# Another order of the loads: the first attention's first, feed-forward pieces one by one between the weights

**Trace summary.** One profiled execution on the slowest core, in us unless ns is written; L12 is line 12 of the kernel. 1 busy time (PEld: TensorE's weight loads), 2 busy tenths in 40 slices (PEclk: granted clock), 3 DMA queues, 4 the chain that ended last, 5 costly groups with the idle time before them and its releaser, 6 DMA issues.

```text
span 132.7 us, 1572 instructions; the slowest of 8 cores (129.4 to 132.7 us)
## 1 busy us (share of the span) xinstructions
PE 115.1 (87%) x506; PEld 82.6 (62%) x506; DVE 108.7 (82%) x180; ACT 54.6 (41%) x98; POOL 77.6 (58%) x46
## 2 busy tenths in 40 slices
PE   6669999969599971999999999529999997998991
PEld 7655647823588841344798899425435446887991
DVE  0521796799996599997999999999998999999931
ACT  4001307801554632246632091647615454373530
POOL 1005145698452999199749956195999199580300
PEclk9999999999977997569888888875888888888888
DMA  4899999899999993000040048200000000000001
GB/s 157 189 325 290 304 336 343 96 326 347 348 338 314 342 373 138 0 0 0 15 151 0 0 127 223 84 0 5 0 0 2 0 0 0 0 0 0 5 0 40
DMA packets 4331, 17.31 MB, mean 130 GB/s; under 512 B 610, under 2 KB 867, under 8 KB 3299
## 3 DMA queue, kind: packets, MB, share of 16 engines
q1 hardware_dynamic: 4324, 17.22, 41.4%
HBM read 17.09 MB, written 0.13 MB: 130 GB/s over the span
## 4 chain that ended last, share of the span: by engine, by line
PE 54%; DVE 29%; issue 10%; DMA 4%; SPq 1%; ACT 0%; DVEq 0%
PE bank L815 18%; PE bank L967 7%; PE bank L821 5%; PE bank L849 5%; PE last_bank L986 5%; DMA ctx_sb<-in_ctx 4%; PE bank L933 3%; PE bank L909 3%; PE bank L839 2%; DVE xn L675 2%; DVE h_sb L581 2%; DVE xn L650 2%; DVE h_sb L574 2%; DVE scl L570 2%; DVE h_sb L578 2%
## 5 line engine op out<-in xcount | busy, mean ns | idle before, releaser
L400 POOL TENSOR_TENSOR raw<-raw,rcp 128x1024 f32<-128x1024 f32 (+2 forms) x15 | 27.2, 1814 | 33.1 <-DVE rcp L611 33.0
L416 POOL TENSOR_TENSOR raw<-raw,scl 128x1024 f32<-128x1024 f32 (+2 forms) x15 | 28.1, 1878 | 8.2 <-DVE raw L581 7.9
L967 PE MATMUL bank<-wgu,xqT 128*128 128x512 f32 (+2 forms) x64 | 24.8, 549 | 0.0
L567 DVE TENSOR_REDUCE amx<-raw 128x64 f32<-128x1024 f32 (+2 forms) x15 | 16.6, 1107 | 7.0 <-DMA raw<-in_w_gate_up 7.0
L967 PEld LDWEIGHTS bank<-wgu,xqT 128*128 128x128 f32 x64 | 13.0, 230 | 9.4 <-issue 8.9
L821 PE MATMUL bank<-early_sb,raw 128*128 128x128 f32 x110 | 17.4, 305 | 0.0
L821 PEld LDWEIGHTS bank<-early_sb,raw 128*128 128x128 f32 x110 | 14.8, 156 | 2.7 <-issue 2.0
L422 ACT ACTIVATE wgu<-bank 128x512 f32<-128x512 f32 x22 | 12.4, 592 | 5.2 <-PE bank L821 5.1
L404 POOL TENSOR_TENSOR raw<-raw,vb 128x1024 f32<-128x1024 f32 (+1 forms) x5 | 10.9, 2185 | 4.4 <-ACT vb L512 4.4
L518 ACT ACTIVATE va<-raw 128x1024 f32<-128x1024 f32 (+2 forms) x10 | 9.5, 946 | 6.8 <-POOL raw L400 3.5
L581 DVE SCALAR_TENSOR_TENSOR raw<-va,raw 128x1024 f32<-128x1024 f32 (+2 forms) x10 | 11.2, 1119 | 0.1
(11 more groups left out here) (120 smaller groups left out, 195.7 us busy)
## 6 DMA issues: line engine op xcount, KB each, us to landing
raw<-in_w_gate_up SPq DMA_DIRECT2D x11, 512.0 KB, 13.9
wk<-in_Wk SPq DMA_DIRECT2D x1, 1024.0 KB, 9.5
wq<-in_Wq SPq DMA_DIRECT2D x1, 1024.0 KB, 13.4
wv<-in_Wv SPq DMA_DIRECT2D x1, 1024.0 KB, 15.9
wo<-in_Wo SPq DMA_DIRECT2D x1, 1024.0 KB, 23.9
wk<-in_Wkk SPq DMA_DIRECT2D x1, 1024.0 KB, 17.5
wv<-in_Wvv SPq DMA_DIRECT2D x1, 1024.0 KB, 10.9
wq<-in_Wqq SPq DMA_DIRECT2D x1, 1024.0 KB, 14.4
```

What stands on the lines that cost most here:

```text
L400: pool.tensor_tensor(blocks(piece(i)), blocks(piece(i)), per_block(rcp[:, i % NI, :], i), ALU.mult).then_inc(s["pool_norm"], 1)
L416: pool.tensor_tensor(blocks(piece(i)), blocks(piece(i)), per_block(scl[:, i % NS, :], i), ALU.mult).then_inc(s["pool_w"], 1)
L567: return mark(dve.tensor_reduce(dst, blocks(data), AX_X, ALU.max, apply_absolute_value=True))
L967: ins = pe.matmul(dst[:, 0:w], xqT[:, k, :], wgu[:, "gu".index(st), k, a:a + w], start=k == 0, stop=k == KT - 1)
```

**Old kernel.**

| what | value |
|---|---|
| time, median of 3 runs | 135.08 us (134.23 to 136.27) |
| span of the profiled execution, slowest core | 132.7 us |
| spans of the 8 cores | 129.4 to 132.7 us |
| busy: TensorE (PE) | 115.1 us, 87% |
| busy: VectorE (DVE) | 108.7 us, 82% |
| busy: GpSimd (POOL) | 77.6 us, 58% |
| busy: ScalarE (ACT) | 54.6 us, 41% |
| loaded from HBM | 17.09 MB |
| longest wait for a load on VectorE: pieces | 7.0 us in 2 waits |
| wait of VectorE for the load of x | 2.9 us |
| sizes of the loads | each weight 1024 KB, a gate-up piece 512, ctx and x 256 each, early 192, late 483.5, rows 13, bqc 2, bout 256, down pieces 384 and 320 |

**Task.**

```python
x = x + xattn(layernorm(x), ctx, ctx, Wq, bq, Wk, bk, Wv, bv, Wo, bo)   # autocorrelation attention: FFT, top 4 lags
x = x + attn(layernorm(x), W_qkv, b_qkv, W_out, b_out)                  # q/|q| times the sum over t of k/|k| * v
x = x + ffn(layernorm(x), w_gate, w_up, w_down)                         # every operand through fp4, in blocks of 16

def fp4_quant_dequant(x):
    xb = x.reshape(*x.shape[:-1], -1, 16)
    scale = maximum(max(abs(xb), -1, keepdims=True) / 6.0, 1e-12)
    idx = searchsorted(MID, abs(xb / scale))
    return (GRID[idx] * sign(xb) * scale).reshape(x.shape)
```

**Change tried.** The list of loads is put in another order; every load, its size and its wait stay the same, and so do the lists of the engines.

```diff
 LOADS = """
-    piece0 rows early ctx piece1 wk x late bqc wq piece2 wv piece3 bout piece4 wo piece5 wkk piece6 piece7 wvv
-    piece8 wqq piece9 wout piece10 piece11 piece12 piece13 piece14
+    early ctx rows wk x late piece0 wq bqc piece1 wv piece2 wo piece3 bout wkk piece4 wvv piece5 wqq piece6 wout
+    piece7 piece8 piece9 piece10 piece11 piece12 piece13 piece14
 """
```

**Forecast.** The order in which VectorE meets its data was taken to bound the start: 6.2 us later, 1.7 returned, leaving 4.5, plus 1.0 for the clock makes 5.5, and 0.2 for piece 5; forecast 140.8 us, range 138.0 to 144.0.

**After the run.** Slower: a run takes 10.5% more time than it did.

| | new list | before |
|---|---|---|
| time, median of 4 runs each | 147.39 us (146.98 to 148.38) | 135.53 us (134.23 to 136.27) |
| ratio, with its 95% interval | 1.105 (1.094 to 1.116) | 1 |
| span of the profiled execution, slowest core | 145.6 us | 132.7 us |
| spans of the 8 cores | 140.2 to 145.6 us | 129.4 to 132.7 us |

The kernel is slower by 11.9 us in the medians. The ratio is over the quotient of the medians (1.088) because it goes by executions in which neither half of the chip ran at a lower clock than the other. Taken on the lowest time before (134.23 us), the ratio makes a loss of about 14 us.

A forecast was written before the change was run, and what follows sets the result against it.

The forecast's parts named there:

- the late start: First product of q and k: 4.5 us later with xn, plus 1.0 us for TensorE's clock, sum 5.5 us.
- piece 0 near 13.2 us, piece 1 near 18.3, xn 6.2 us later: VectorE's start: at about 303 KB/us both pieces land then; statistics of x start near 19.5 us instead of 13.29.
- 1.7 us come back at the transform, 1 us for the clock: TensorE after xn: transform no longer waits behind the key product, 1.7 us returned; slower clock after idling costs 1 us.
- 1 us for the clock is all: TensorE after some 10 us idle: lower clock costs 1 us on the transform and q products; no other clock cost counted.
- 0.2 us for piece 5: Load queue: piece 5 now waits behind a weight load that needs the value product, adding 0.2 us.
- nothing gives it back: VectorE behind the q products: one in-order program, 82% busy with few waits, so the 5.5 us shift stays.

**Why the prediction missed.**

The direction and the first mechanism were right: slower, because VectorE meets pieces 0 and 1 ahead of x. The size was not: 5.7 us were forecast and 11.9 us measured, 147.39 us and so outside the range up to 144.0. Two terms carry most of the miss: the late start, forecast at 5.5 us and worth 7.4, and the wait at piece 5, forecast at 0.2 us and worth about 3. They leave 1.4 us that no run assigns.

**The main cause is the late start, 7.4 us.** VectorE's fixed list reduces pieces 0 and 1 before it takes the statistics of x, and in the new list of loads piece 0 is complete only after 2.7 MB and piece 1 after 4.3 MB. With pieces 5 to 7 loaded in time but the start of the new list kept, the kernel took 145.19 us; with the old start put back as well it took 137.81 us, against 137.88 us of the kernel before on the same chip. What shows that it is the order on VectorE, and not the late bytes themselves: with the new list of loads untouched and only the statistics of x (and the copies of the key side on ScalarE) moved ahead of the pieces, the kernel took 142.10 us, 1.2 us over the 140.92 us that the old start of the loads gave on that chip with the rest of the new list kept.

**Step "piece 0 near 13.2 us, piece 1 near 18.3, xn 6.2 us later": mis-sized.** On the slowest core piece 0 was reduced at 14.79 us, piece 1 at 20.17, and xn started at 24.79 us, 8.5 us later than before (16.26); over all cores it was 7.4 us. The pace between the two pieces was the smaller part of these 2.3 us: 1,538 KB in 5.38 us are 286 KB/us instead of 303, 0.3 us. The larger part, 1.6 us, lies ahead of piece 0: 2,737 KB stand in the list up to its end and it was there at 14.79 us, where the old list had brought 2,765 KB by 13.29 us. The forecast took the bytes of the list as moving one load after the other at one pace. By the records of the DMA engines 185 GB/s flowed in the first 10 us, against 223 before, and when piece 0 was there some 3.4 MB had moved, 0.6 MB of it from loads behind it in the list. Why the start flowed more slowly isn't shown. The last 0.4 us came between the statistics and xn: one scale that takes 0.14 us in the kernel before took 1.24 us and ended at 23.56 us, GpSimd's multiplication beside it at 23.51.

**Step "1.7 us come back at the transform, 1 us for the clock": nearly right.** TensorE began the transform 0.14 us after xn was ready, where before it began 1.72 us after, so 1.6 us came back. From there to the first product of q and k it took 5.29 us instead of 3.83, so 1.5 us went to the slower clock, where 1 us was put. The first product came 8.4 us later than before, not 5.5.

**Step "1 us for the clock is all": a term was missing.** The value product took 5.87 us where it had taken 3.70, and VectorE waited 2.7 us for what follows it instead of 0.2; the shift grew from 8.4 to 10.8 us. Over the eight cores it took 5.4 us instead of 3.7 in the median, and the shift grew by 1.2 us. Filling TensorE's first wait with idle products left that product at 5.4 to 5.8 us, so that wait isn't its cause. With the old start back and pieces 5 to 7 in time it took 5.45 us on the slowest core, and the kernel lost no time against the kernel before on the same chip. How long the product takes in the kernel before on that chip is not known, so how much of this term belongs to the change stays open.

**Step "0.2 us for piece 5": the term that failed most, about 3 us instead.** The forecast saw that piece 5 now stands behind a weight load (wvv) that waits for the value product, and put 0.2 us on it without working it out. The old list had pieces 5, 6 and 7 ahead of wvv. In the new list nothing was loaded from some 36 us to 45.4 us, VectorE then idled 6.2 us for piece 5 and 1.1 us for piece 6, and the shift grew to 15.4 us at the second statistics. Some of it was waiting it did anyway: the kernel before waited 2.6 us for TensorE at that place, and the new one doesn't. With the start put back and this wait kept, the kernel took 140.92 us (139.50 to 141.32), 3.1 us over the 137.81 us (136.24 to 139.06) without it. The two parts, 7.4 and 3.1 us, add to 10.5 us; the new list lost 10.8 and 11.9 us by medians in its two measurements, both on other chips, and whether the two delays cost more together than apart stays open.

**Step "nothing gives it back": a little does.** On the slowest core the shift fell by 1.6 us from the second statistics to the second xn (15.4 to 13.8 us) and by 0.8 us more up to the last step (13.0 us).

**What to carry to other kernels.**

A load's rank must be read against the fixed list of the engine that uses it first: loading an operand earlier helps nothing while that engine's list has a later load in front of it. Where one queue issues all loads, each wait in it holds back everything behind; so ask for each load what waits stand ahead of it, and place loads whose buffers are free ahead of those whose buffers are not. When a load order changes, walk the whole list against the times at which each consumer wants its data, not only its head.

**What the runs showed of the hardware.**

**Some short VectorE steps last until GpSimd's end.** In the new kernel a scale of 128x64 took 1.82 us, where another took 0.19; it ended at 34.55 us, and GpSimd's addition of 128x1024 at 34.50. These are VectorE's line and GpSimd's:

```profile
32.73 1.82 DVE L570 TENSOR_SCALAR scl<-amx 128x64 f32<-128x64 f32 x1
```

```profile
32.37 2.13 POOL L404 TENSOR_TENSOR raw<-raw,vb 128x1024 f32<-128x1024 f32 x1 [1.01 <-ACT vb L512]
```

The Trainium skill, "SBUF — State Buffer", section "SBUF: two separate sides", says that VectorE and GpSimd share one port pair under an exclusive lock, held for a whole instruction by whichever starts first, and that a VectorE instruction takes part in it when it runs in a two-port mode, as tensor_scalar can, or has two inputs in SBUF. By that rule, the trace agrees: 1.82 us against 0.19 us. xn too, a tensor_scalar of 128x512, took 2.17 us beside a multiplication of GpSimd, and 0.55 us in the kernel with the statistics of x ahead of the pieces, where GpSimd ran nothing at the time.

**TensorE's clock after an idle stretch.** It ran nothing from 15.9 to 27.1 us, and the granted clock of that stretch was 0.68 and of the next 5 us 0.67 (start:end, length, busy us and instructions of PE, PEld, DVE, ACT, POOL, then PEclk, DMA share, GB/s):

```profile
16.00:27.00 11.00, 0.00 (x0) 0.00 (x0) 7.41 (x17) 1.84 (x3) 3.86 (x2) 0.68 0.99 320
27.00:32.00 5.00, 4.90 (x18) 3.85 (x19) 3.43 (x3) 2.82 (x4) 1.93 (x1) 0.67 0.61 213
```

The transform took 2.05 us at the lower of the two levels (1.2 GHz), where it took 1.06 us before at the upper (2.4 GHz). The Trainium skill, "TensorE: Matmul & The Clock Gate", section "Part 1: The HAM clock gate", says that the throttled clock is the idle state and that activity releases it. By that rule, the trace agrees: with the idle stretch filled, the same transform took 1.13 us on seven of the eight cores (2.05 us on the eighth).

**A step between the two levels, not only on a whole die.** With 68 idle products of 128x128 added while TensorE waits for xn, the value product of the second attention took 4.37 us or more on cores 0 to 3 and 3.60 to 3.62 us on cores 4 to 7; in the new list it took 3.60 us on all eight. With the old start back and pieces 5 to 7 in time, and no such products added, it took 4.38 us on cores 0, 1, 4 and 5, 4.08 us on core 6, and 3.60 to 3.67 us on the other three. The first of these rows is of the kernel with the added products on core 1, the second of the new list:

```profile
72.13 4.37 PE L815 MATMUL bank<-wv,xT 128*128 128x512 f32 x8
```

```profile
75.48 3.60 PE L815 MATMUL bank<-wv,xT 128*128 128x512 f32 x8
```

The Trainium skill, "TensorE: Matmul & The Clock Gate", section "Part 1: The HAM clock gate", tells of a peak-current limit that takes a whole die (four cores) to 13/16 of the clock once three of its cores run dense matmuls. By that rule, the trace agrees in the size, 3.60 over 4.37 being 0.82, but in the grouping only in part: with the added products it was all four cores of one die, in the other kernel two cores of each die took 4.38 us and the two beside them 3.60 to 4.08 us. There the measurement decides. Nor are the added products shown to be the cause, as the step came without them too. Whether it took back the 1.6 us won early no run isolates.
